# An AdaLN attention and mixture-of-experts block on 8 cores: the first modulation load in two, x in pairs of rows, the job lists placed anew

### What does this kernel compute?

```python
mod = (_silu(L0_c) @ L0_wmod).reshape(L0_c.shape[0], 6, 1, -1)
sa, ca, ga, sb, cb, gb = ...
h = _layernorm(x) * (1 + ca) + sa            # x: (2, 1024, 256)
x = x + ga * attn(h)                         # ga, gb: magnitude at least 0.25
h = _layernorm(x) * (1 + cb) + sb
x = x + gb * ffn(h)

def attn(x):                                 # 16 query heads of 128, one key/value head
    xn = _layernorm(x, g_norm)
    q, k, v = xn @ Wq, (xn @ Wkv)[..., :128], (xn @ Wkv)[..., 128:]
    q, k = l2norm(q * 16) * 4, l2norm(k) * 4
    out = softmax(q @ k.T) @ v               # per head
    return _layernorm(out @ Wout, g_out)

def ffn(x):                                  # 8 experts, inner 176, top 2 of the router
    w = softmax(top2(x @ router_w.T))
    return sum(w_e * (silu(gate_e(x)) * up_e(x)) @ w2_e.T)
```

### Which lines change?

The first modulation weights (shift and scale columns of the first norm) come in two loads, the scale half first, each with a semaphore, and `cs` makes the two scale columns before the two shift columns. The host lays x out so that one partition's two rows of a pair stand side by side: 2,048 contiguous bytes where there were two rows of 1,024. x's second pair is issued ahead of Wq's first piece. Of the products of zeros on TensorE, three stand where five stood at the start, and one is new between `cs` and `xt0`. The lists of jobs and banks are replaced throughout.

```diff
-    "cs:S01 xt0:O1 xt1:S00 me0:S11 wm:Y me1:S01 qp00:X vr0:S00 qp01:S11 xt2:O1 kv0:O0 vr1:S10 ...
+    "cs:S01 xt0:S10 xt1:S11 me0:S01 wm:Y me1:O1 qp00:S01 vr0:S00 qp01:S10 xt2:X kv0:S00 vr1:Y ...
...
-POOL_ORDER = [... "q10", "k3", "q11", "k4", ...]
+POOL_ORDER = [... "q10", "q11", "k3", "k4", ...]
...
-PE_START = ["zeroa5", "cs", "xt0", "xt1", "zerob1", "me0", "wm", "me1", "qp00", "vr0", "qp01", "xt2", "kv0", "vr1", "kv1", "vr2", "kv2", "qp10",
-            "xt3", "qp11", "xt4", "vr3", "kv3", "qt00", "qt01", "kt0", "kv4", "qt10", "vr4", "mod1", "mod2", "kt1", "kt2", "kt3", "qt11"]
-PE_FIRST = []
-PE_MID = {4: ["qp21"], 9: ["wo00", "wo01"], 14: ["wo03", "qp30"], 15: ["qp31"], 17: ["wo10"], 18: ["z11", "wo11"], 20: ["qt30", "wo12"],
-          25: ["z20", "z21"], 26: ["ht0", "wo20", "lg0"], 27: ["wo21"], 30: ["up0"]}
-PE_AT = {0: ["kt4", "qp20"], 7: ["qt20"], 8: ["z00"], 10: ["z01", "qt21"], 13: ["wo02"], 16: ["z10"], 20: ["wo13"], 21: ["qt31"], 28: ["wo22"],
-         30: ["wo23"],
+PE_START = ["zeroa3", "cs", "zeroc1", "xt0", "zerob1", "xt1", "me0", "wm", "me1", "qp00", "vr0", "qp01", "xt2", "kv0", "vr1", "kv1", "kv2", "vr2",
+            "qp10", "xt3", "qp11", "xt4", "vr3", "qt00", "kv3", "kv4", "vr4", "kt0", "qt01", "mod1", "mod2", "kt1", "qt10", "qt11"]
+PE_FIRST = ["kt2", "kt3", "kt4", "qp20"]
+PE_MID = {3: ["qt20"], 9: ["wo00", "wo01"], 11: ["wo03"], 15: ["qp31"], 16: ["z10"], 17: ["wo10", "wo11"], 20: ["qt30"], 25: ["z21"],
+          26: ["wo20", "ht0"], 27: ["wo22"], 28: ["wo23"]}
+PE_AT = {0: ["qp21"], 8: ["z00"], 10: ["z01", "wo02"], 12: ["qt21"], 13: ["qp30"], 16: ["z11"], 18: ["wo12"], 19: ["wo13"], 20: ["qt31"],
+         24: ["z20"], 26: ["lg0", "wo21"], 30: ["up0"],
...
-DVE_AT = {... 20: ["wo12", "wo13", ">c0"], 24: ["<d0", "m0", "z20", "z21"], 25: ["lg0"]}
+DVE_MID = {1: ["qs20"], 6: ["qs21"], 20: [">c0"], 21: ["<c0", "qt30", "x0", "qt31"], 25: ["wo20"], 27: ["rw0", "wo22"]}
...
-                sp.dma_start(x_tiles(p), x.rearrange("(t p) f -> p t f", p=P)[:, 2 * p:2 * p + 2, :]).then_inc(dma_x[p], 16)
+                sp.dma_start(x_tiles(p).rearrange("p t f -> p (t f)"), x_wide[p, :, :]).then_inc(dma_x[p], 16)
...
+            def load_first_mod(lo, landed):
+                sp.dma_start(wmod_sb[:, 0, :, lo:lo + D], wmod[0, :, :].rearrange("p (k f) -> p k f", k=KC)[:, :, lo:lo + D]).then_inc(landed, 16)
...
             load_x(0)
-            load_mod(0)
+            load_first_mod(D, dma_scale)
+            load_first_mod(0, dma_mod[0])
             sp.dma_start(wkv_sb[:, :, :].rearrange("p k f -> p (k f)"), wkv).then_inc(dma_wkv, 16)
+            load_x(1)
             load_wq(0)
-            load_x(1)
             load_wq(1)
...
-                    pe.wait_ge(dma_mod[0], 16)
-                    take(job)
-                    for c in range(2 * KC):
+                    pe.wait_ge(dma_scale, 16)
+                    take(job)
+                    for c in (2, 3, 0, 1):
+                        if c == 0:
+                            pe.wait_ge(dma_mod[0], 16)
...
+def side_by_side(x):
+
+    return x.reshape(PAIRS, 2, P, D).transpose(0, 2, 1, 3).reshape(PAIRS, P, 2 * D)
```

More of the change, by code:

```diff
@@ L50 @@
 JOB_BANKS = (
[3 rows of a table removed]
-    "ht0:Y wo20:X lg0:Y wo21:Y wo22:Y wo23:Y z30:X z31:Y wo30:X wo31:Y wo32:X wo33:Y at00:X ht1:Y at01:X lg1:Y at02:X at10:X at11:X at12:X").split()
[3 rows of a table added]
+    "wo20:X ht0:Y lg0:X wo21:Y wo22:X wo23:Y z30:X z31:Y wo30:X wo31:Y wo32:X wo33:Y at00:X at01:X ht1:X at02:X lg1:Y at10:Y at11:X at12:Y").split()
 BANK_JOBS = {}
@@ L79 @@
 UNITS = ((0,), (1,), (2, 3), (4, 5), (6, 7))
-POOL_ORDER = ["a0", "a1", "q00", "a2", "k0", "q01", "k1", "k2", "q10", "k3", "q11", "k4", "q20", "q21", "q30", "q31", "c0", "d0", "c1", "d1"]
+POOL_ORDER = ["a0", "a1", "q00", "a2", "k0", "q01", "k1", "k2", "q10", "q11", "k3", "k4", "q20", "q21", "q30", "q31", "c0", "d0", "c1", "d1"]
 ROOTS = [name for name in POOL_ORDER if name[0] != "q"]
@@ L91 @@
-PE_AT = {0: ["kt4", "qp20"], 7: ["qt20"], 8: ["z00"], 10: ["z01", "qt21"], 13: ["wo02"], 16: ["z10"], 20: ["wo13"], 21: ["qt31"], 28: ["wo22"],
-         30: ["wo23"],
-         32: ["z30", "z31", "wo30", "wo31", "wo32", "wo33", "up1", "up2", "at00", "up3", "down00", "ht1", "at01", "lg1", "up4", "up5", "at02", "down01", "down02", "at10", "up6", "up7", "at11", "down10", "at12", "down11", "down12"]}
-ACT_START = ["gw", "xt0", "xt1", "xg0", "za2", "qp00", "xt2", "kv0", "qp01", "kv1", "xg1", "za3", "vh0", "kv2", "za4", "xt3", "qp10", "vh1", "xt4",
-             "kv3", "qt00", "qt01", "kt0", "qp11", "kv4", "qt10", "vh2", "vh3", "mod1", "mod2", "kt1", "kt2", "qt11", "kt3", "vh4"]
@@ L97 @@
-ACT_MID = {1: ["kt4"], 12: ["qt21"], 15: ["qp30"], 17: ["oc1"], 22: ["qt31"], 26: ["ht0"]}
-ACT_AT = {3: ["qp20"], 5: ["qp21"], 8: ["qt20", "oc0"], 16: ["qp31"], 20: ["qt30"], 25: ["oc2"], 26: ["ex0"]}
-ACT_END = ["oc3", "silu0", "silu1", "silu2", "at00", "ht1", "silu3", "ex1", "at01", "silu4", "silu5", "at02", "at10", "silu6", "silu7", "at11",
-           "at12"]
-DVE_START = ["zo0", "zo1", "cs", "st2", "me0", ">a1", "ws", "<a1", "st3", "vr0", "st4", "me1", ">a2", ">k0", "vr1", "<a2", "<k0", ">k1", "ks0",
-             "vr2", "sr", "vl0", "qs00", ">k2", "<k1", "ks1", "qs01", "vl1", "<k2", "vr3", "ks2", ">k3", "qt00", "qs10", "kt0", "qt01", "<k3", "ks3",
-             "vr4", ">k4", "vl2", "vl3", "qs11", "<k4", "kt1", "ks4", "qt10", "qt11", "kt2", "kt3", "vl4", "kt4"]
@@ L105 @@
[L105 to L110, removed]
@@ L113, in block_program @@
-def block_program(nc, x, wq, wkv, wout, g_out, w1, w2, wmod, consts, out):
+PE_START = ["zeroa3", "cs", "zeroc1", "xt0", "zerob1", "xt1", "me0", "wm", "me1", "qp00", "vr0", "qp01", "xt2", "kv0", "vr1", "kv1", "kv2", "vr2",
[3 more added lines that the diff above has]
+          26: ["wo20", "ht0"], 27: ["wo22"], 28: ["wo23"]}
@@ new lines @@
+PE_AT = {0: ["qp21"], 8: ["z00"], 10: ["z01", "wo02"], 12: ["qt21"], 13: ["qp30"], 16: ["z11"], 18: ["wo12"], 19: ["wo13"], 20: ["qt31"],
+         24: ["z20"], 26: ["lg0", "wo21"], 30: ["up0"],
+         32: ["z30", "z31", "wo30", "wo31", "wo32", "wo33", "up1", "up2", "at00", "up3", "at01", "down00", "ht1", "down01", "at02", "lg1", "up4", "down02", "up5", "up6", "at10", "up7", "at11", "down10", "at12", "down11", "down12"]}
+ACT_START = ["gw", "xt0", "xt1", "xg0", "za2", "qp00", "qp01", "xt2", "xg1", "kv0", "kv1", "kv2", "za3", "za4", "xt3", "vh0", "qp10", "qp11", "xt4",
+             "qt00", "vh1", "kv3", "vh2", "kv4", "kt0", "qt01", "mod1", "mod2", "vh3", "kt1", "qt10", "qt11", "vh4", "kt2", "kt3", "kt4"]
@@ new lines @@
+ACT_MID = {1: ["qp20"], 2: ["qp21"], 14: ["qp30"], 17: ["oc1"], 22: ["qt31"], 25: ["oc2"], 26: ["ht0"], 27: ["ex0"]}
+ACT_AT = {7: ["qt20"], 8: ["oc0"], 13: ["qt21"], 15: ["qp31"], 20: ["qt30"]}
+ACT_END = ["oc3", "silu0", "silu1", "silu2", "at00", "at01", "silu3", "ht1", "at02", "ex1", "silu4", "silu5", "silu6", "at10", "silu7", "at11",
+           "at12"]
+DVE_START = ["zo0", "cs", "zo1", "st2", ">a1", "me0", "<a1", "st3", "vr0", "st4", "ws", "me1", ">a2", ">k0", "vr1", "<a2", "<k0", "qs00", "vr2",
+             ">k1", ">k2", "ks0", "vl0", "sr", "qs01", "<k1", "<k2", "ks1", "vr3", "ks2", "vl1", "qt00", "qs10", "vr4", ">k3", ">k4", "kt0", "qt01",
+             "qs11", "vl2", "<k3", "ks3", "<k4", "ks4", "vl3", "kt1", "qt10", "kt2", "kt3", "qt11", "kt4", "vl4"]
@@ new lines @@
+DVE_MID = {1: ["qs20"], 6: ["qs21"], 20: [">c0"], 21: ["<c0", "qt30", "x0", "qt31"], 25: ["wo20"], 27: ["rw0", "wo22"]}
+DVE_AT = {0: ["rows"], 7: ["qt20", "z00"], 8: ["wo00", "wo01"], 9: ["z01", "wo02"], 10: ["wo03"], 12: ["qt21"], 14: ["qs30"],
+          15: ["z10", "qs31", "z11"], 16: ["wo10"], 18: ["wo11", "wo12"], 19: ["wo13"], 24: [">d0", "z20", "<d0", "z21", "m0"], 25: ["lg0", "wo21"]}
+DVE_END = ["wo23", "z30", "z31", "wo30", "wo31", "wo32", "wo33", "gated0", ">c1", "gated1", "<c1", "x1", ">d1", "gated2", "<d1", "m1", "gated3",
+           "lg1", "rw1", "out0", "gated4", "gated5", "gated6", "gated7", "out1"]
@@ L114, in block_program @@
+def block_program(nc, x_wide, wq, wkv, wout, g_out, w1, w2, wmod, consts, out):
     ctx = ExitStack()
@@ L230, in block_program @@
         dma_mod = [sem(f"dma_mod{c}") for c in range(3)]
+        dma_scale = sem("dma_scale")
         dma_wq = [sem(f"dma_wq{i}") for i in range(4)]
@@ L1103 @@
         b = core // QUARTERS
-        own = dict(shared, x=x[b][rows_of(core)], consts=np.concatenate(small + [cond[b].reshape(KC, P).T], axis=1))
+        own = dict(shared, x=side_by_side(x[b][rows_of(core)]), consts=np.concatenate(small + [cond[b].reshape(KC, P).T], axis=1))
         maps.append({f"in_{name}": np.ascontiguousarray(own[name]) for name in order})
```

### Where does the old version spend its time?

How to read it: one execution, slowest core, us unless ns; L and a number is a source line. 1 busy time by engine, 2 the same in 40 slices (tenths; PEclk the granted TensorE clock), 3 DMA queues, 4 the chain that set the end, 5 groups by cost and what they waited for, 6 DMA issues and landing times.

```text
span 191.9 us, 2501 instructions; the slowest of 8 cores (189.5 to 191.9 us)
## 1 busy us (share of the span) xinstructions
PE 183.2 (95%) x806; PEld 137.9 (72%) x806; DVE 146.4 (76%) x313; ACT 107.7 (56%) x220; POOL 34.5 (18%) x66
## 2 busy tenths in 40 slices
PE   6989699999999999999999999999999989999993
PEld 3565558577868788886688888688877856777682
DVE  2457657968988989998658998999999988852311
ACT  3156867697967576574866556672856050273230
POOL 0113836600367000000760002030000001100000
PEclk9999999999999999999999999999999999999999
DMA  3997781006990000000000000000000000000000
GB/s 90 266 323 214 268 314 51 0 0 212 282 388 24 0 0 3 2 0 0 0 2 3 0 0 0 0 0 3 0 0 2 0 0 0 3 0 0 27 0 27
DMA packets 4124, 12.03 MB, mean 63 GB/s; under 512 B 400, under 2 KB 1936, under 8 KB 3984
## 3 DMA queue, kind: packets, MB, share of 16 engines
q1 hardware_dynamic: 4112, 11.88, 19.1%
HBM read 11.61 MB, written 0.26 MB: 62 GB/s over the span
## 4 chain that ended last, share of the span: by engine, by line
PE 53%; DVE 11%; issue 2%; POOL 1%; DVEq 0%; POOLq 0%
PE pO L1039 15%; PE pS L1017 12%; PE pS L982 10%; PE pO L993 5%; PE pY L948 3%; DVE plo L824 3%; DVE psums L834 3%; PE pX L948 3%; DVE acc L691 2%; PE pX L968 1%; PE pY L940 1%; PE pX L926 1%; PE pY L926 1%; POOL root_y L352 1%; DVE z_sums L677 1%
## 5 line engine op out<-in xcount | busy, mean ns | idle before, releaser
L1017 PE MATMUL pS<-qT,kT 128*128 128x512 f32 x192 | 50.6, 399 | 0.0
L524 ACT ACTIVATE phi<-pS 128x1024 fp32r<-128x1024 f32 x32 | 33.0, 1032 | 25.3 <-PE pS L1017 25.3
L1017 PEld LDWEIGHTS pS<-qT,kT 128*128 128x128 f32 x192 | 35.5, 188 | 8.0 <-issue 0.5
L824 DVE TENSOR_TENSOR plo<-p,phi 128x1024 fp32r<-128x1024 f32 x32 | 39.0, 1220 | 1.9 <-ACT p L530 1.5
L1039 PE MATMUL pO<-phi,v 128*128 128x512 f32 x128 | 37.3, 413 | 0.0
L530 ACT ACTIVATE p<-pS 128x1024 f32<-128x1024 f32 x32 | 33.0, 1031 | 0.0
L834 DVE TENSOR_TENSOR psums<-psums,p 128x1024 f32<-128x1024 f32 x24 | 29.3, 1220 | 0.2
L1039 PEld LDWEIGHTS pO<-phi,v 128*128 128x128 f32 x128 | 23.9, 188 | 6.2 <-issue 1.0
L352 POOL TENSOR_TENSOR root_y<-root_v,pool_c 128x2 f32<-128x2 f32 (+2 forms) x12 | 10.8, 900 | 75.9 <-DVE root_v L578 74.2
L1039 PE MATMUL pO<-plo,v 128*128 128x512 f32 x64 | 20.2, 396 | 0.6 <-DVE plo L824 0.6
L982 PE MATMUL pS<-w_sb,hT 128*128 128x352 f32 x64 | 19.8, 460 | 0.0
(11 more groups left out here) (176 smaller groups left out, 242.3 us busy)
## 6 DMA issues: line engine op xcount, KB each, us to landing
w_sb<-in_w SPq DMA_DIRECT2D x4, 704.0 KB, 9.2
wq_sb<-in_wq SPq DMA_DIRECT2D x4, 512.0 KB, 13.0
wout_sb<-in_wout SPq DMA_DIRECT2D x4, 512.0 KB, 18.5
wmod_sb<-in_wmod SPq DMA_DIRECT2D x3, 512.0 KB, 12.2
w_sb<-in_w SPq DMA_DIRECT2D x1, 1408.0 KB, 13.6
x_rest<-in_x SPq DMA_DIRECT2D x3, 256.0 KB, 10.0
x_own<-in_x SPq DMA_DIRECT2D x1, 256.0 KB, 3.8
wkv_sb<-in_wkv SPq DMA_DIRECT2D x1, 256.0 KB, 6.7
```

The lines of the kernel that those rows point to most:

```text
L524: nc.scalar.activation(phi[:, t % 3, :].rearrange("p (c n) -> p c n", c=CH), src, ACT.Exp, scale=16.0).then_inc(phi_ready, 1)
L824: nc.vector.tensor_tensor(plo[:, t % 2, :], p32[:, t % 3, :], phi[:, t % 3, :], ALU.subtract).then_inc(plo_ready, 1)
L1017: mm = pe.matmul(pS[t % 2][:, c, :], kT[:, a, j * P:(j + 1) * P], qT[:, g % 2, m, c * BANK:(c + 1) * BANK], start=(s == 0), stop=(s == 2))
```

### How long did it take before?

| quantity | value |
|---|---|
| median of three runs | 193.75 us (193.68 to 195.69) |
| the profiled execution's own time | 193.73 us |
| its span, slowest core | 191.9 us (cores: 189.5 to 191.9) |
| TensorE (PE) busy | 183.2 us, 95% of the span |
| VectorE (DVE) busy | 146.4 us, 76% |
| ScalarE (ACT) busy | 107.7 us, 56% |
| GpSimd (POOL) busy | 34.5 us, 18% |
| read from HBM | 11.61 MB |
| granted TensorE clock | 1.000 on this core |

### What was predicted before the run?

TensorE was taken to bound the kernel, busy 183.2 of 191.9 us. The sum was 193.75 - 0.3 (load) - 0.4 (steps) = 193.05 us; predicted 193.0 us, 8 times in 10 between 191.7 and 194.2.

### Did it help?

Run time stayed within half a per cent, down by 0.41%.

The changed kernel takes 193.03 us, median of 20 runs (191.41 to 193.52), the kernel before 193.69 us in 20 runs beside it. The ratio is 0.9959, 95% interval 0.9942 to 0.9976: 0.4% faster, and clear of noise. The profiled execution took 193.36 us, with a span of 191.6 us on its slowest core, core 0; before, core 3 was slowest with 191.9 us.

The account below looks back on a forecast made before the run.

Parts of the forecast that it names:

- Zero products removed give nothing by themselves, as they stand ahead of a wait.: TensorE's start: fewer zero instructions ahead of the modulation columns, counted as no gain by themselves.
- The granted clock is 1.00 in every slice: TensorE over the whole profile before: granted clock 1.00, so what can be won is its idle time.
- The columns half a microsecond or more earlier: Start: modulation columns 0.5 to 0.8 us earlier, with the scale half landing first and fewer zeros ahead.
- the next wait: First projection with Wq's third piece, at 24.38 us after 1.84 us idle; nearly all of the start's gain runs into it.
- The load of Wq earlier by a net 0.3 us: Load queue ahead of Wq's third piece: x's gain less the modulation weights' loss, net 0.3 us with a wide margin.
- The 217 GB/s between 15 and 20 us: DMA rate in the stretch with x's 1 KB rows, against 315 GB/s before it; 2 KB rows should move faster.
- 0.6 to 1.2: Load of x's 1 MB in rows of 2 KB: an estimated 0.6 to 1.2 us won.
- Splitting the modulation weights: Start's loads: the first 512 KB of modulation weights go in pieces of 1 KB, 0.5 to 0.8 us lost.
- 0.4 us in the attention steps: Steps: new places of jobs could take away two waits, 0.38 and 0.32 us; counted as 0.4 us won.
- the 0.38 us for the low part, the 0.32 us for the accumulated heads: A wait in the steps that the new places of jobs could take away.
- The way to a slower kernel: Moved jobs crowd VectorE (76% busy) or key transposes wait: some 0.3 us in four places, no load gain, 195.0 us.

### Why the prediction held as a sum and missed in its steps

The main cause of the measured outcome: the change contains two gains of 1.2 to 1.8 us each, and takes most of them back by letting TensorE's clock fall. With the zeros as they were and all else changed, the kernel takes 190.98 us and has a ratio of 0.9821 to the kernel before; with the zeros as changed it takes 193.03 us, a ratio of 0.9959. That is 2.0 us by the times and 1.4% or 2.7 us by the ratios, from two chips. On one chip, two kernels that both lack zeros had a mean clock of 0.991 or less on 149 of 160 core spans, and the one with the zeros back on none of 32. That the forecast of 193.05 us was met (193.03 us) is luck: a missed loss and two gains sized too small cancelled.

- **"Zero products removed give nothing by themselves, as they stand ahead of a wait."** This step failed. They compute nothing that is used, but they kept TensorE busy while the modulation weights landed. With three instead of five at the start, TensorE stood idle 2.16 us on the slowest core in the middle of the modulation columns, and its granted clock was 0.50 from 8 to 12 us, that is 1.2 instead of 2.4 GHz, and 0.66 from 12 to 16 us. That core came to the projection with the third piece of Wq 4.04 us later than a core of the same execution that kept its clock. Putting the zeros back brought every core's clock to 0.998 or more; changing only the zeros in the old kernel brought every core's down to 0.981 to 0.989 in the traced execution, and made it 0.5% slower.
- **"The granted clock is 1.00 in every slice", read as a fact of the kernel.** It was a fact of one execution of a schedule with hardly a gap at the start, and the change edits just that. In 22 executions on another chip the kernel before had a mean clock of 0.991 or less on 27 of 176 core spans. Nor does the row tell all of the first microseconds: there ten zero instructions took 6.51 us, 0.65 us each, where two behind the columns took 1.02 us together. The page of the Trainium skill "TensorE: Matmul & The Clock Gate", section "What's actually happening", says that the throttled state is the default and that activity releases it. The traces agree as far as they go: the slow first zeros speak for a start at the lower level, though the row reads 1.00 there, and after the change 0.50 sets in at 7.9 us, inside the idle time from 6.80 to 8.96 us. In windows of half a microsecond there is no level between the two, only windows that mix them.
- **The columns half a microsecond or more earlier, of no use because of the next wait.** The first part held on seven of the eight cores, where the columns were done 0.5 to 2.0 us earlier than on the same core before; on the slowest core they were done 0.6 us later (10.83 us against 10.24). What it won was lost again where the clock fell behind the columns: one core had them 1.4 us earlier and came to the projection with the third piece of Wq 1.8 us later. The second part, that the next wait takes the gain, failed, since that wait went away. After the change only one core of eight still waited for the third piece of Wq (0.60 us), so time lost or won at the start now reaches the end.
- **The load of Wq earlier by a net 0.3 us.** The direction was right and the size too small. The pairs of rows alone are worth 0.94% (interval 0.53 to 1.35%), 1.8 us, or 1.3 us against those executions of the kernel before in which no core lost clock, because they take away most of a wait of 0.90 to 1.84 us on the four slowest cores. The reasoning behind the 0.3 us was wrong as well. The 217 GB/s between 15 and 20 us were put down to rows of 1 KB, but four other cores of the same execution moved 352 to 374 GB/s in that stretch with the same rows. The estimate also did not follow its own rates: 1 MB takes 4.8 us at 217 GB/s and 3.3 us at 315, so x would have won 1.5 us and not 0.6 to 1.2. The pairs did not raise the rate up to the projection (236 GB/s before and 232 with them on one core). "Perfetto Trace Analysis" in the Trainium skill, section "DMA Optimizations", says that DMAs under 2 KB carry significant overhead for each transfer; here the gain did not come through the rate. Splitting the modulation weights, priced at 0.5 to 0.8 us lost, had no effect that the runs can tell (ratios 0.9959 with it and 0.9967 without, the latter known to 0.4%). The other new thing in the queue, x's second pair ahead of Wq's first piece, was not run by itself.
- **0.4 us in the attention steps.** Mis-sized: it is 1.2 us. With the lists alone the stretch from the projection to the end takes 166.1 to 166.4 us on every core, against 167.4 to 167.8. Of the two waits counted on, only the 0.38 us for the low part went away; the 0.32 us for the accumulated heads stayed. VectorE's share of the chain that ended last fell from 11% to 1% with the lists alone. The waits of TensorE that the profile lists hold about 0.5 us of the 1.2: 0.6 to 0.7 us for low parts are gone, and the wait for the sums grew by 0.15. Where the rest lies is not shown.
- **The way to a slower kernel**, jobs crowding VectorE, did not happen. The danger was in the one part that had been priced at nothing.

The parts fit together within their intervals: 0.9927 for the lists times 0.9906 for the layout of x is 0.9834, and all parts but the zeros measured 0.9821 (0.9767 to 0.9875). The changed zeros then cost 1.4% by the ratios and not the 0.5% that they cost alone; in the old kernel the wait for Wq hides part of the loss, where four waits of 0.90 to 1.84 us shrank to one of 0.59 us.

### What carries over to other kernels?

Work whose result nobody uses may be holding a clock. Before taking it away, look at what ends the wait behind it, and price the stretch that follows at the lower clock too: here 2 us of idle time led to some 7 us at half clock on the slowest core. When several waits stand in a row, a gain ahead of the longest one counts only once that one is gone, and so does a loss; changes to a start are worth measuring together. On 8 cores read a suspicious window on all of them before giving it a cause: one look at a neighbour would have shown that the low DMA rate was not the rows' doing.

### What did the runs show of the hardware?

Neighbouring cores did not share the loads' rate evenly. From 15 to 20 us, with all cores loading, exactly one core of each pair 0 and 1, 2 and 3, 4 and 5, 6 and 7 was slow, in every one of the seven profiled executions: 155 to 244 GB/s against 294 to 380. Two pairs of the kernel before, in windows of each core (the last column is GB/s):

```profile
core 0: us, PE busy (x) PEld busy (x) DVE busy (x) ACT busy (x) POOL busy (x), PEclk, DMA share, GB/s
15.00:20.00 5.00, 5.00 (x23) 3.25 (x22) 3.30 (x16) 3.68 (x20) 2.42 (x7) 1.00 1.03 374
...
15.00:20.00 5.00, 5.00 (x23) 3.16 (x22) 3.37 (x16) 3.75 (x19) 2.32 (x7) 1.00 0.86 209
...
core 4: us, PE busy (x) PEld busy (x) DVE busy (x) ACT busy (x) POOL busy (x), PEclk, DMA share, GB/s
15.00:20.00 5.00, 5.00 (x23) 3.23 (x22) 3.29 (x16) 3.67 (x19) 2.24 (x7) 1.00 0.92 219
...
15.00:20.00 5.00, 5.00 (x23) 3.19 (x22) 3.29 (x16) 3.67 (x19) 2.29 (x7) 1.00 1.00 352
```

The second row of each pair is core 1 and core 5. In the first pair the lower core is the fast one, in the second the upper one. The pairs' sums are 583 and 571 GB/s. Which core of a pair is slow differs between the profiled executions, one of each kernel, and in the kernel before the slow ones (1, 3, 4 and 6) were the four that waited for Wq and the four with the longest spans. "HBM Reference" in the Trainium skill, section "Specifications (TRN2)", says that the two cores of a domain share its bandwidth and that each gets about half when both stream. A shared total fits what is seen here, the even halves do not in this stretch. That the pairs compete for something is an inference from these rates; no run here loaded on one core of a pair alone.

The clock's fall did not go by the length of the idle time alone. With the modulation weights in one load, a core that had waited 0.54 us kept 1.000, while one that had waited 0.29 us came to 0.991. In the changed kernel one core has no wait listed at the columns and still came to 0.991, 3.4 us at half clock: its window from 10 to 12.5 us reads 0.50 throughout. So the missing zeros are shown as the cause, by putting them back; that the idle time itself, and not also the little work of the one-column products around it, brings the clock down is not shown.
